# A norm row that waits for its own square: one semaphore wait changed in a transformer layer on eight cores

### What is the reference?

```python
ckv = _layernorm(x @ W_dkv, kv_ln_w, kv_ln_b)       # 4096 x 1365 for each sequence
KV = ckv @ W_ukv                                    # 1365 x 3840
Kn = KV[..., :K_NOPE].reshape(Bsz, Sq, DIM_HEADS, DH).transpose(0, 2, 1, 3)   # 14 heads of 128
V = KV[..., K_NOPE:].reshape(Bsz, Sq, N_HEADS, DH).transpose(0, 2, 1, 3)
...
scores = jnp.einsum('bhqd,bhkd->bhqk', q, k) / jnp.sqrt(jnp.float32(DH))
attn = jax.nn.softmax(scores, axis=-1)
```

### Which lines change?

`knorm_sq` returns the semaphore and the count that its own square brings it to. The caller keeps this pair with the pending block, and `knorm_row` waits for it before its matmul in place of the latest count of `g_kn2`. The waits of the other steps are unchanged.

```diff
@@ knorm_sq
             src_freed_gate.freed(g_kn2)
-
-        def knorm_row(h_, kt_, si2, ri):
+            return (g_kn2.s, g_kn2.s.n)
+
+        def knorm_row(h_, kt_, si2, ri, sqw):
             pbg = self.pg[4 + ri % 2]
             pbv = self.pb[4 + ri % 2]
             self.mm(pbv[0:1, 0:512], self.ones_cb[:], ksqs[si2][:],
-                    True, True, list(pbg.pw()) + list(g_kn2.cw()),
+                    True, True, list(pbg.pw()) + [sqw],
                     pbg.pi())
@@ the loop over blocks
-                knorm_sq(ocl % 2, evst[si][:], g_ev[si].cw(), g_ev[si])
+                sqw = knorm_sq(ocl % 2, evst[si][:], g_ev[si].cw(), g_ev[si])
                 if pend_kn:
-                    h_p, kt_p, si_p = pend_kn.pop(0)
-                    knorm_row(h_p, kt_p, si_p, rown)
+                    h_p, kt_p, si_p, w_p = pend_kn.pop(0)
+                    knorm_row(h_p, kt_p, si_p, rown, w_p)
                     rown += 1
-                pend_kn.append((ocl, kt, ocl % 2))
+                pend_kn.append((ocl, kt, ocl % 2, sqw))
         while pend_kn:
-            h_p, kt_p, si_p = pend_kn.pop(0)
-            knorm_row(h_p, kt_p, si_p, rown)
+            h_p, kt_p, si_p, w_p = pend_kn.pop(0)
+            knorm_row(h_p, kt_p, si_p, rown, w_p)
             rown += 1
```

### What did one profiled run look like?

One profiled execution on the slowest core, in us unless ns is written; L12 is line 12 of the kernel. 1 busy time (PEld: TensorE's weight loads), 2 busy tenths in 40 slices (PEclk: granted clock), 3 DMA queues, 4 the chain that ended last, 5 costly groups with the idle time before them and its releaser, 6 DMA issues.

```text
span 8521.0 us, 75919 instructions; the slowest of 8 cores (8461.0 to 8521.0 us)
## 1 busy us (share of the span) xinstructions
PE 5927.1 (70%) x24349; PEld 2355.8 (28%) x24816; DVE 1746.9 (21%) x2859; ACT 2494.2 (29%) x4029; POOL 833.0 (10%) x1482
## 2 busy tenths in 40 slices
PE   1555546557567258537863788389999958999993
PEld 1222222223212111111121122144444424444441
DVE  0222321100022112111111111112222241323234
ACT  1222223321144147216731577121111112111111
POOL 1000000000000000000000000022222211212120
PEclk9877779988778677778886888699999989999996
DMA  4311121132322321232223221332222232323232
GB/s 105 68 59 59 54 60 39 45 75 73 83 40 62 89 46 46 81 73 58 55 72 75 67 55 50 99 102 70 79 73 76 74 129 79 89 60 89 60 89 74
DMA packets 411043, 603.59 MB, mean 71 GB/s; under 512 B 118952, under 2 KB 315002, under 8 KB 394020
## 3 DMA queue, kind: packets, MB, share of 16 engines
q0 software_dynamic: 213792, 344.37, 16.9%
q1 hardware_dynamic: 196868, 254.34, 9.2%
HBM read 461.87 MB, written 95.07 MB: 65 GB/s over the span
## 4 chain that ended last, share of the span: by engine, by line
PE 57%; DMA 16%; ACT 9%; DVE 8%; issue 6%; SPq 2%; POOL 1%; ACTq 0%; DVEq 0%; another core or an unknown queue 0%; POOLq 0%
PE pq L269 56%; SPq L111 2%; DMA wotr<-wots 2%; DVE stats L286 2%; DMA wstr<-wqcat 2%; DMA wstr<-wdq 1%; DMA wots<-wost 1%; DMA xa<-xkv 1%; ACT junkA L292 1%; DMA ckvts<-ckvTst 1%; DMA xf<-x1s 1%; PE pq L273 1%; DMA x1ts<-x1Tst 1%; DMA vrows<-evst 1%; DMA ckvT_sb<-ckvts 1%
## 5 line engine op out<-in xcount | busy, mean ns | idle before, releaser
L269 PE MATMUL pq<-x1T,gsl 128*128 128x512 bf16 x4014 | 923.4, 380 | 147.0 <-ACT gT L1388 106.3
L269 PE MATMUL pq<-dsl,fT 128*128 128x512 bf16 x4014 | 884.8, 379 | 54.6 <-DVE fT L1421 50.4
L269 PE MATMUL pq<-x1T,usl 128*128 128x512 bf16 x4014 | 919.7, 379 | 4.3
L1090 ACT ACTIVATE U<-pq,nch_sb 128x512 bf16<-128x512 f32 x1280 | 852.3, 685 | 217.2 <-PE pq L269 203.8
L269 PE MATMUL pq<-U 128*128 128x512 bf16 x1273 | 550.4, 432 | 156.1 <-ACT U L1090 106.9
L1465 DVE TENSOR_TENSOR acc<-pq,acc 128x512 f32<-128x512 f32 x960 | 595.8, 682 | 303.8 <-PE pq L269 288.8
L1388 ACT ACTIVATE gT<-pq,sgt_sb 128x512 bf16<-128x512 f32 x256 | 175.9, 687 | 1528.7 <-PE pq L269 1526.2
L269 PEld LDWEIGHTS pq<-x1T,gsl 128*128 128x128 bf16 x4096 | 401.5, 98 | 629.3 <-issue 149.1
L269 PEld LDWEIGHTS pq<-dsl,fT 128*128 128x128 bf16 x4096 | 400.5, 98 | 538.9 <-issue 65.2
L269 PE MATMUL pq<-U,ones_cb 128*1 128x512 bf16 x1280 | 538.4, 421 | 4.5 <-ACT U L1090 3.4
L269 PEld LDWEIGHTS pq<-x1T,usl 128*128 128x128 bf16 x4096 | 400.8, 98 | 483.3
(11 more groups left out here) (132 smaller groups left out, 4476.8 us busy)
## 6 DMA issues: line engine op xcount, KB each, us to landing
gsl<-wg POOLq DMA_DIRECT2D x512, 128.0 KB, 2.5
usl<-wu POOLq DMA_DIRECT2D x512, 128.0 KB, 2.6
dsl<-wd POOLq DMA_DIRECT2D x128, 512.0 KB, 4.9
xa<-xkv SPq DMA_DIRECT2D x32, 1024.0 KB
wotr<-wots SPq DMA_DIRECT2D x128, 256.0 KB, 2.8
ckvT_sb<-ckvts SPq DMA_DIRECT2D x160, 128.0 KB
vrows<-evst SPq DMA_DIRECT2D x128, 128.0 KB, 1.8
wstr<-wdq POOLq DMA_DIRECT2D x64, 256.0 KB, 3.7
```

Of the source, the lines that this page charges most:

```text
L269: h.matmul(o, a, b, start=s1, stop=s2)), waits, incs)
L1090: h.activation(out=o, in_=i, func=AF.Exp, bias=bb, scale=1.0)),
```

### How fast was the old version?

| what | value |
|---|---|
| time, median of 2 runs | 8520.56 us (8512.05 to 8529.06) |
| time of the profiled execution | 8522.73 us |
| its span on the slowest core (core 0) | 8521.0 us |
| spans of the 8 cores | 8461.0 to 8521.0 us |
| granted TensorE clock, mean, of each core | 0.852 to 0.856 |
| TensorE matmul busy | 5927.1 us, 70% |
| ScalarE busy | 2494.2 us, 29% |
| VectorE busy | 1746.9 us, 21% |
| first and last key block's store issued | 1213.0 and 1784.2 us |

### What was expected?

TensorE was taken to bound the key half, idle at each block's norm row. 104 blocks x 1.82 us gave 189 us, about 171 us if the loop binds; 8521 - 187 gave about 8334 us, range 8310 to 8362.

### Faster or slower?

Change in run time: -2.2%.

The changed kernel is faster: the ratio of its time to that of the kernel before is 0.978, 95% interval 0.9764 to 0.9795, which on 8520.56 us is about 8333 us, or 187 us less (175 to 201).

What follows compares the result with a forecast made beforehand.

Steps and rivals of the forecast that it cites:

- TensorE sets the pace and the wait is what it loses: Key half, each block: TensorE bounds it and idles 1.65 us of 4.51 us; without the wait the period falls about 1.82 us.
- the slower ending: Key half: denser TensorE gets only its lower clock, period 5.38 us, about 8611 us; slower by over 2% had chance 0.01.
- 104 of 112 blocks gain: Key half: the last block of each of 8 strips gains nothing, the next load ending its wait; 104 x 1.82 = 189 us.
- The loop of square, row copy and maxima would just fit: Key half, next bound: at most 2.38 us plus a hand-over, under 2.69 us; if binding near 2.87 us, about 171 us gained.
- Twelve matmuls in 2.69 us: Key half, new block period: eleven matmuls and the norm row at 0.224 us each, a spacing taken from the value half.
- Nothing later absorbs it: Value half and following stages: they start behind the key half, so none of its gain is lost there.

### Why was the prediction right, and where it was off?

**The main cause.** TensorE stood idle for 1.65 us after every key block, because the norm row of the block before waited for the square of the block just finished; the change lets the row go on the square that it reads, and the idle time is gone. On core 5, whose clock in the key half was 0.92 before and 0.91 after, TensorE's waits for squares between the first and the last store of the key half went from 182.7 us to none, the period of a block from 4.51 to 2.79 us, and the key half from 573.2 to 393.8 us. The whole kernel's ratio of 0.978 (0.9764 to 0.9795) stands for 175 to 201 us, and this half gave 179.7 us of them in the mean of cores 4 to 7. Three runs bear the cause out. With the early row kept but the same square awaited by the next block's first matmul, the key half went back to 533.7 to 542.1 us. With the old wait at every second block, which brings back 48 exposed waits of 104, it took 474 us, 46% of the way back. With the old wait at the last block of each strip only, it took 391.6 us in the mean of eight cores, against 390.3 us without it.

**TensorE sets the pace and the wait is what it loses: right.** On core 5 the granted clock in the key half was 0.92 before and 0.91 after, so no better clock made the gain, and the slower ending, in which a denser TensorE falls to its lower level, did not come about.

**104 of 112 blocks gain: right.** At the end of a strip TensorE waits for the next strip's load, which is issued only after the last block's eviction. On core 5 the 7 waits for loads grew from 50.5 to 67.8 us when the waits for squares went, and fell to 51.9 us when they were put back there alone. By the measured periods 104 x (4.51 - 2.79) = 179 us, against the 179.7 us measured on cores 4 to 7 (183.3 and 186.5 us on cores 0 and 1).

**The loop of square, row copy and maxima would just fit: right.** These steps are tied in a loop by the one semaphore, and the prediction put the loop at no more than 2.38 us and a hand-over. After the change it takes 2.32 us on core 5 from the square's start (1284.76) to the end of the running maximum (1286.93 + 0.15). The period is 2.79 us, and the square waits for its eviction, not for the loop.

**Twelve matmuls in 2.69 us: mis-sized.** The prediction's new period was twelve times 0.224 us, as if the norm row were a matmul like the others. The 0.224 us is a stretch of 16.59 us in the value half divided by the 74 matmuls on record in it. In that stretch the ScalarE evictions follow each other every 2.38 us for eleven matmuls:

```profile
1902.28 0.59 ACT L737 CAST evst<-pq 128x512 bf16<-128x512 f32 x1 [1.79 <-DMA vrows<-evst]
1904.66 0.58 ACT L737 CAST evst<-pq 128x512 bf16<-128x512 f32 x1 [1.79 <-DMA vrows<-evst]
```

So a matmul is 0.216 us (2.38 / 11). The stretch then holds about 76 of them ((16.59 - 0.38) / 0.216 + 1), and two seem to have left no record: of the 176 matmuls of its strip (16 blocks of eleven) the trace has 6 + 166.

```profile
1875.80 2.72 PE L269 MATMUL pq<-wuk_sb,ckvT_sb 128*128 128x512 bf16 x6 [9.51 <-DMA ckvT_sb<-ckvts]
1878.74 37.67 PE L269 MATMUL pq<-wuk_sb,ckvT_sb 128*128 128x512 bf16 x166 [0.22 <-issue]
```

The row takes the rest of the 2.79 us, 0.41 us. Its weight is a single column of ones. With 128 columns of ones instead the period was 2.60 us and the row 0.22 us. The eleven matmuls were put 0.09 us too long in sum and the row 0.19 us too short; 0.10 us too little in 104 periods made the forecast saving about 10 us too large for the key half (189 us against the 179.7 us of cores 4 to 7).

The Trainium skill, "TensorE: Matmul & The Clock Gate", section "Back-to-back issue gap", gives about 216 ns as the isolated gap of matmuls with 512 columns; the trace agrees with its 0.216 us. The same section gives about 131 ns for a stream of weight loads and matmuls with 512 columns; the value half is such a stream, and it does not agree.

**Nothing later absorbs it: nearly right, and in part open.** In the profiled execution of the changed kernel the value half, first to last store, took 391.4 to 394.2 us on cores 4 to 7, against 383.1 to 384.9 us before, so 6 to 11 us of the gain were lost there again. On core 5 most of it (8.3 us) is TensorE's 7 waits for strip loads, which grew from 65.9 to 74.2 us. The lengthening does not go with the shorter key half: with 128 columns of ones, where the key half took 368 us, the value half took 382.0 to 384.2 us, and where the idle time was moved to the next block and the key half took 539 and 542 us again, it took 394.9 and 393.4 us on two cores and 384.0 and 382.5 us on two others. What makes it longer isn't shown.

**The time: within a few us, in part by luck.** The sum of the prediction gave 189 us, 171 us if the loop had set the pace, and 187 us was taken off, for which it gives no working. The period was put too short by 0.10 us, and the ratio's interval is 26 us wide, so 8333 us against the forecast 8334 us is closer than the terms deserve.

### What carries over to other kernels?

A semaphore that counts the steps of several interleaved pieces of work makes "the latest count" a wait for the newest piece. Where a step was delayed by one iteration so that its input is ready, it must wait for that input's own count, or the delay buys nothing: here 1.65 us of 4.51 us in each block. Before summing up such waits, take out those behind which another wait stands ready, as at the strip ends here; and price a small matmul in a stream by its own spacing, not by that of its neighbours.

### What did the hardware show that was not expected?

- A matmul of 512 columns with one weight column cost 0.41 us in a stream of matmuls with 128 weight columns, and 0.22 us with 128 equal weight columns, though it writes 128 rows in place of one then. The narrow load itself was short (0.08 us, the wide one 0.10 us), but it began only with its matmul, 0.42 us after the load before it had ended, while the wide one began 0.22 us ahead. The Trainium skill, "TensorE: Matmul & The Clock Gate", section "LDWEIGHTS (loading the stationary operand)", has the time of a load go by its columns at 1.2 per ns, by which one column would take under 1 ns and 128 columns 107 ns (an estimate by that formula). The traces show 79 ns for one column, which does not agree, and 99 ns for 128, which is near it. Why the narrow load isn't drawn ahead isn't shown.
- These waits added up without touching each other: with every second wait put back, the periods alternated between 2.79 and 4.51 us, the two values of the kernels with none and with all of them.
